# Five of the 196 source-side tiles of sums gathered row by row from the queues of SyncE and ScalarE

### What is the reference?

```python
h = jnp.maximum(_layernorm(x), 0.0)
agg = segment_sum(edge_weight[:, None] * (h @ w)[src], dst)       # layer 0
x = x + jnp.maximum(agg + b, 0.0)
h = jnp.maximum(_layernorm(x), 0.0)
hid = jnp.maximum(concatenate([h[dst], h[src], edge_attr], axis=1) @ W1 + b1, 0.0)
x = x + segment_sum(hid @ W2 + b2, dst)                           # layer 1
```

### Which lines change?

The last tile of groups 18, 31, 44 (SyncE) and 22, 41 (ScalarE) is no longer gathered by GpSimd. Its 128 rows of 192 bytes are loaded by 128 DMAs of one row each, whose start is read from a small table in SBUF into a register. After each chunk SyncE issues 16 rows and ScalarE 12 (8 in the last part of a tile), so that a tile takes 8 chunks on SyncE and 11 on ScalarE; SyncE's rows end with chunk 23 and ScalarE's with chunk 21. The five groups have buffers of their own. The table of row starts is made at the beginning with one transpose of TensorE, two operations of VectorE, and the waits for them. In the diff the tensor and semaphore declarations are left out.

```diff
+
+ROW_TILE, ROW_BYTES = GT - 1, 4 * D
+SP_GROUPS, ACT_GROUPS = (18, 31, 44), (22, 41)
+ROW_GROUPS = SP_GROUPS + ACT_GROUPS
+SP_ROWS, ACT_ROWS = 16, 12
...
+
+        def pool_tiles(phase, g):
+            return GT - (phase == 1 and g in rows_gathered)
+
+        def gathered_until(seq):
+            return 16 * sum(pool_tiles(*divmod(q, NG)) for q in range(seq % IN_FLIGHT, seq + 1, IN_FLIGHT))
+
+        def agg_slot(g):
+            return IN_FLIGHT + ROW_GROUPS.index(g) if g in ROW_GROUPS else g % IN_FLIGHT
+
+        agg_bytes = agg.rearrange("n d -> (n d)").bitcast(mybir.dt.uint8)
+
+        def gather_rows(eng, engine, g, first, count):
+            row = agg_src[:, agg_slot(g), ROW_TILE, :].bitcast(mybir.dt.uint8)
+            _, starts = nc.values_load_multi_w_load_instructions(
+                row_at[g:g + 1, first:first + count], engines=[engine],
+                skip_runtime_bounds_check_because="a node's id times a row's bytes: the table has a row for every id")
+            for p, start in enumerate(starts, first):
+                eng.dma_start(row[p:p + 1, :], agg_bytes[bass.ds(start, ROW_BYTES)].rearrange("(a d) -> a d", a=1))\
+                    .then_inc(rows_gathered[g], 16)
...
 
+            sp.wait_ge(row_at_ready, 1)
             sp.wait_ge(added1, 16 * NT)
...
                     load(nxt)
+                k, n = divmod(c, P // SP_ROWS)
+                if k < len(SP_GROUPS):
+                    gather_rows(sp, mybir.EngineType.SP, SP_GROUPS[k], n * SP_ROWS, SP_ROWS)
...
             pool.wait_ge(added1, 16 * NT)
-            for i in range(NT):
-                gather_agg(i)
+            for g in range(NG):
+                for t in range(pool_tiles(1, g)):
+                    gather_agg(g * GT + t)
...
             nc.vector.tensor_scalar(ident[:, :], count[:, 0:P], place[:, :], None, ALU.is_equal).then_inc(consts_ready, 1)
+            dve.wait_ge(ids_loaded, 16)
+            nc.vector.tensor_copy(row_cols[:, :], ids_all[:, :, 0, ROW_TILE]).then_inc(row_cols_ready, 1)
+            dve.wait_ge(row_cols_turned, 1)
+            nc.vector.tensor_scalar(row_at[:, :], ps_hid[0:NG, 0:P], float(ROW_BYTES), None, ALU.mult).then_inc(row_at_ready, 1)
             dve.wait_ge(lines_loaded, 16)
...
-            dve.wait_ge(ids_loaded, 16)
...
             def wait_gathered(seq):
-                dve.wait_ge(gathered[seq % IN_FLIGHT], 16 * GT * (seq // IN_FLIGHT + 1))
+                dve.wait_ge(gathered[seq % IN_FLIGHT], gathered_until(seq))
...
                 if g < NG:
-                    rows = agg_src[:, g % IN_FLIGHT, :, :]
+                    rows = agg_src[:, agg_slot(g), :, :]
                     wait_gathered(seq)
+                    if g in rows_gathered:
+                        dve.wait_ge(rows_gathered[g], 16 * P)
                     passed(nc.vector.scalar_tensor_tensor(out=rows, in0=rows, scalar=0.0, in1=cat[:, tiles_of(g), to_src],
                                                           op0=ALU.max, op1=ALU.add))
                     centre(seq, rows)
...
-
+                k, n = divmod(c, -(-P // ACT_ROWS))
+                if k < len(ACT_GROUPS):
+                    first = n * ACT_ROWS
+                    gather_rows(act, mybir.EngineType.Activation, ACT_GROUPS[k], first, min(ACT_ROWS, P - first))
+
+            act.wait_ge(row_at_ready, 1)
+            act.wait_ge(added1, 16 * NT)
             for g in range(NG + 1):
                 if g < NG:
...
         def _(pe):
+            pe.wait_ge(consts_ready, 2)
+            pe.wait_ge(row_cols_ready, 1)
+            nc.tensor.transpose(ps_hid[0:NG, 0:P], row_cols[:, :], ident[:, :]).then_inc(row_cols_turned, 1)
             pe.wait_ge(consts_ready, 3)
```

More of the change, by code:

```diff
@@ L71, in gnn_kernel @@
         row_all = sb("row_all", [P, NT], i32)
+        row_cols = sb("row_cols", [P, NG])
+        row_at = sb("row_at", [NG, P], i32)
         lines_i = sb("lines_i", [NG, GE], i32)
@@ L81, in gnn_kernel @@
         dense = work[:, 0:DENSE_SLOTS * 2 * CHUNK * D].rearrange("p (s k n) -> p s k n", s=DENSE_SLOTS, k=2)
-        agg_src = sb("agg_src", [P, IN_FLIGHT, GT, D])
+        agg_src = sb("agg_src", [P, IN_FLIGHT + len(ROW_GROUPS), GT, D])
         total = sb("total", [P, GT])
@@ L108, in gnn_kernel @@
         bias_filled, filled, out_spare_filled = sem("bias_filled"), sem("filled"), sem("out_spare_filled")
+        row_cols_ready, row_cols_turned, row_at_ready = sem("row_cols_ready"), sem("row_cols_turned"), sem("row_at_ready")
+        rows_gathered = {g: sem(f"rows_gathered{g}") for g in ROW_GROUPS}
         step = sem("step")
@@ L192, in gather_agg @@
             def gather_agg(i):
-                gather(1, i, agg, agg_src[:, i // GT % IN_FLIGHT, i % GT, :], 0)
+                gather(1, i, agg, agg_src[:, agg_slot(i // GT), i % GT, :], 0)
             def gather_x1(i):
```

### Where does the old version spend its time?

One profiled execution on the slowest core, in us unless ns is written; L12 is line 12 of the kernel. 1 busy time (PEld: TensorE's weight loads), 2 busy tenths in 40 slices (PEclk: granted clock), 3 DMA queues, 4 the chain that ended last, 5 costly groups with the idle time before them and its releaser, 6 DMA issues.

```text
span 1507.1 us, 9050 instructions
## 1 busy us (share of the span) xinstructions
PE 833.1 (55%) x2254; PEld 310.6 (21%) x2254; DVE 675.7 (45%) x1870; ACT 272.7 (18%) x674; POOL 1184.0 (79%) x984
## 2 busy tenths in 40 slices
PE   4777764655454645100000059889886766676764
PEld 1222221211111211000000023333332322222221
DVE  6767754354434353155555654444442332232231
ACT  1111111101001101022222312222221211121111
POOL 7788888888888888677777777888888888888875
PEclk9878886767667766655555558888887776786767
DMA  9722222222222222489999821222222222222221
GB/s 346 236 23 25 22 21 21 19 21 21 19 20 21 19 21 19 123 299 340 376 342 349 312 56 20 15 16 16 16 16 16 16 15 15 16 15 16 16 13 11
DMA packets 122764, 125.04 MB, mean 83 GB/s; under 512 B 94695, under 2 KB 104743, under 8 KB 122712
## 3 DMA queue, kind: packets, MB, share of 16 engines
q0 software_dynamic: 75264, 24.15, 19.2%
q1 hardware_dynamic: 47448, 100.31, 18.4%
HBM read 56.75 MB, written 67.63 MB: 83 GB/s over the span
## 4 chain that ended last, share of the span: by engine, by line
POOL 56%; DMA 17%; issue 17%; PE 7%; DVE 2%; ACT 1%; POOLq 0%; DVEq 0%
POOL out_rows L202 16%; POOL agg L202 16%; POOL cat L186 14%; POOL agg_src L186 11%; DMA out_rows<-work,row_all 8%; DMA agg<-work,row_all 7%; PE bank L451 4%; DMA agg_src<-agg,ids_all 1%; PE bank L445 1%; DVE work L293 1%; PE bank L466 1%; DMA cat<-x,ids_all 0%; DMA cat<-in_x,ids_all 0%; PE bank L503 0%; DVE var L281 0%
## 5 line engine op out<-in xcount | busy, mean ns | idle before, releaser
L451 PE MATMUL bank<-work,wh 128*48 128x512 f32 x392 | 263.8, 836 | 247.8 <-DVE wh L288 247.8
L202 POOL DMA_INDIRECT out_rows<-work,row_all x196 | 307.6, 1570 | 69.5 <-issue 58.2
L202 POOL DMA_INDIRECT agg<-work,row_all x196 | 307.2, 1568 | 63.8 <-issue 58.8
L293 DVE TENSOR_SCALAR work<-bank,dst_col 128x512 f32<-128x512 f32 x392 | 266.7, 743 | 105.0 <-PE bank L451 105.0
L445 PE MATMUL bank<-lines,ident 49*128 49x512 f32 x196 | 113.9, 664 | 259.1 <-DVE work L321 250.4
L451 PE MATMUL bank<-work,msg 128*48 128x512 f32 x392 | 249.1, 795 | 0.9 <-DVE msg L347 0.9
L186 POOL DMA_INDIRECT cat<-in_x,ids_all x196 | 192.1, 980 | 62.5 <-issue 49.4
L275 DVE TENSOR_REDUCE total<-cat 128x4 f32<-128x192 f32 x98 | 34.2, 349 | 454.3 <-DMA cat<-x,ids_all 231.2
L186 POOL DMA_INDIRECT cat<-x,ids_all x196 | 190.4, 972 | 59.7 <-issue 47.5
L186 POOL DMA_INDIRECT agg_src<-agg,ids_all x196 | 186.3, 951 | 61.2 <-issue 59.1
L381 ACT ACTIVATE sumT<-bank 48x512 f32<-48x512 f32 x98 | 57.8, 590 | 529.5 <-PE bank L451 529.5
(11 more groups left out here) (42 smaller groups left out, 627.0 us busy)
## 6 DMA issues: line engine op xcount, KB each, us to landing
agg<-bias_rows SPq DMA_DIRECT2D x28, 672.0 KB, 12.5
work<-in_x SPq DMA_DIRECT2D x28, 672.0 KB, 7.6
work<-agg SPq DMA_DIRECT2D x28, 672.0 KB, 8.8
x<-work SPq DMA_DIRECT2D x28, 672.0 KB, 4.6
out_rows<-work SPq DMA_DIRECT2D x28, 672.0 KB, 5.7
cat<-in_x,ids_all POOLq DMA_INDIRECT x196, 2.5
cat<-in_ea SPq DMA_DIRECT2D x49, 64.0 KB, 2.1
agg<-work,row_all POOLq DMA_INDIRECT x196, 3.1
```

The source lines that it names most:

```text
L202: pool.indirect_dma_start(to, bass.IndirectOffsetOnAxis(ap=row_all[:, i:i + 1], axis=0), tot_all[:, i, :], None, compute_op=ALU.add).then_ ...
L293: last = nc.vector.tensor_scalar(same[:, g % 2, t, :], ps_dst[g % 2][:, :], dst_col[:, g * GT + t:g * GT + t + 1], None, ALU.is_equal)
L451: last = nc.tensor.matmul(bank[0:D, :], left[:, g % 2, t, :], same[:, g % 2, t, :], start=t == 0, stop=t == GT - 1)
```

### How long did it take before?

| What | Value |
|---|---|
| median time of 3 runs | 1508.5 us |
| time of the profiled execution, and its span | 1509.25 us, 1507.1 us |
| second phase, first gather of `agg` to first gather of x1 (GpSimd) | 627.9 to 874.0 us |
| 680 to 760 us: busy GpSimd, VectorE, ScalarE | 60.5, 44.1, 21.9 of 80 us |
| 680 to 760 us: DMA busy share, bytes moved | 0.96, 352 GB/s (single slices of the phase reach 415) |
| SyncE's queue, wait for VectorE's sum before a chunk's store, second phase | 164.2 us in 28 waits |
| issue of one 64 KB load of edge features on SyncE | 0.368 us median of 49 |
| last dense store issued | 866.7 us |

### What was predicted before the run?

It took GpSimd's gathers to bound the second phase; 64 us lost in VectorE's loop, less catch-up and overlap of perhaps half at best, with GpSimd's gain hidden, gave 25 to 55 us slower: 1538 us, range 1502 to 1575 us.

### What happened to the run time?

Run time went up by 4.1%.

The kernel with the change takes 1570.87 us (median; 1570.47 to 1571.68) against 1508.86 us for the kernel before beside it: a ratio of 1.0409, 95% interval 1.0391 to 1.0427, so 62 us slower. The profiled execution has a span of 1569.5 us.

A forecast was written before the change was run, and what follows sets the result against it.

The forecast's parts named there:

- GpSimd bounds the second phase and five gathers are worth 6.3 us: Second phase: GpSimd's 196 gathers set the pace; taking five away saves 5 x 1.26 = 6.3 us, all on the path.
- a row costs about 0.4 us of its queue: SyncE's and ScalarE's queues: each one-row DMA with its register load takes about 0.4 us to issue.
- SyncE comes out about even: SyncE's queue, dense pass: 16 rows need 6.4 us more per chunk, against 164.2 / 28 = 5.9 us of waiting.
- ScalarE's rows in VectorE's loop are the limit: Between a chunk's ReLU and root: 12 rows add 4.8 us, so VectorE's loop loses 2.9 us in 22 chunks, 64 us.
- the 1.9 us to spare: VectorE's loop: its wait for gathers without the first long one, 51.4 us or 1.9 us per chunk, can absorb added time.
- perhaps half of the loss is caught up again: Dense pass: chunks after the last rows and overlap of ScalarE's rows with other waits return perhaps half the loss at best.
- the 8 us worked out from a faster DMA rate: Chunks after the last rows: six catch up about 1.3 us each, since 352 GB/s can rise to about 410.
- The strongest way to the other side: ScalarE's queue: a 192-byte row issues in 0.15 us or less, 12 fit into 1.9 us, the whole 6.3 us is gained: 1502 us.

### Why the prediction had the direction right and the size and the place wrong

The main cause: SyncE's queue, which issues every load and store of the dense pass, got 16 one-row DMAs and a register load more per chunk. Its work per chunk grew to 11.23 us where GpSimd's gathers had asked for a chunk every 8.28 us, and the last store of the dense pass, for which the third phase waits, came 63 us later. This is shown by a run with SyncE's rows alone, nothing on ScalarE: it took 1569.4 us against 1510.0, 59 us more. The whole change took 1570.9 us against 1508.9, 62 us more, and the two intervals overlap.

- **That GpSimd bounds the second phase and five gathers are worth 6.3 us: right.** With each of the five tiles filled by one DMA of 128 neighbouring rows instead of 128 DMAs, so without gathering them by node, the kernel took 1503.4 us against 1510.0, and the third phase began 6.1 us earlier. The whole change can't show this gain, since another loop ends last.
- **That a row costs about 0.4 us of its queue: too small for SyncE.** A row's issue is 0.32 us, and the load of the row starts takes 2.7 us for 16 rows, which makes 7.9 us per chunk where 6.4 were predicted. The load hardly grows with its rows: 2.3 us for 8 and for 12.
- **That SyncE comes out about even: this step failed.** By the prediction's own numbers 6.4 us against 5.9 left 0.5 us in each of 24 chunks, 12 us, and it put them at nothing. The free time was taken as 164.2 / 28 = 5.9 us per chunk, which counts the 14.9 us before the first chunk; without it, it is 149.3 / 27 = 5.5 us. Against this stand 7.9 us, which accounts for 2.4 of the 2.95 us lost per chunk; the chunk's own four DMAs, 0.3 us longer on average, and gaps between issues make up the rest. The queue never waited again in the steady part (22.7 us of waits in the phase, 15.2 of them before the first store and the rest before the last). The loop dismissed as even was the one that set the time. A run with 8 rows per chunk, whose queue needs 8.2 us, lost nothing (ratio 0.9992, 0.9983 to 1.0002); one with 12 rows needs 9.45 us and took 1526.8 us against 1510.7.
- **That ScalarE's rows in VectorE's loop are the limit and cost 2.9 us in each of 22 chunks: the mechanism is real, the place and the size were wrong.** With only ScalarE's two tiles moved, the kernel took 1532.9 us against 1510.0. ScalarE's root came 4.8 us after the chunk's ReLU, as predicted, but the chunks were only 9.75 us apart instead of 8.34, 1.4 us lost and not 2.9. The prediction charged VectorE with all of the 4.8 us. In a chunk of that run VectorE waited for only 3.5 us of them, because it does the chunk's three sums (1.7 us) in the meantime; 3.5 less the 1.9 us to spare is 1.6, near the 1.4 measured. In the whole change VectorE's waits for the root are there too (87.1 us, 8.0 before) and hide behind SyncE.
- **That perhaps half of the loss is caught up again: wrong.** Only the last three stores, after SyncE's last rows, came closer, 4.3 us apart instead of 7.3: 9 us of 71. That this is near the 8 us worked out from a faster DMA rate is luck. Two of the three stores came 3.1 and 1.2 us behind the one ahead, without a wait, because their sums were done and SyncE had no rows to issue in between; from 900 to 920 us the DMA engines moved 252 GB/s. Nothing else was given back, and so the forecast of 1538 us was 33 us short while its upper end, 1575 us, held. That the forecast lies near the 1532.9 us of ScalarE's rows alone is luck as well: it reckoned 64 us of loss where 22 x 1.4 = 31 came, and then took off about half.
- **The strongest way to the other side, that 12 rows fit into 1.9 us at 0.15 us each, did not come:** the rows of the change are at best 0.32 us apart on SyncE and 0.30 us on ScalarE, so that 12 take about 3.6 us.

A load of small transfers on the DMA engines is no part of it: their busy share fell from 0.92 to 0.77 between 640 and 860 us, and taking 256 of the 640 rows away (ScalarE's) left the loss whole.

The Trainium skill, "DMA: Bandwidth & Descriptors", section "Issuing engines are not separate DMA queues", says that starting DMAs from several engines saves only the sequencer time of starting them, "which is usually small relative to the DMA itself". For rows of 192 bytes this trace shows the unusual case: 128 of them need 128 x 0.32 = 41 us of a queue, where GpSimd's one indirect DMA for the tile needs 1.25 us of its engine. The transfers themselves are small beside it: the 256 rows that ScalarE issued took 0.1% of the 16 DMA engines' time between 620 and 940 us.

### What carries over to other kernels?

A queue that feeds a pipeline is a loop with a period of its own: add up what it issues per turn, register loads included, and compare it with the pace of the loop that sets the time now, leaving the first long wait out of its free time. Of several loops that a change loads, the slowest alone counts, so price each one before naming one, and don't sum them. Work taken from the bounding engine is a gain only as long as every queue that takes it over stays under that pace; here eight one-row DMAs per chunk did and twelve did not.

### What was not expected of the hardware?

- One instruction that loads row starts into SyncE's registers takes a median of 2.3 us for 8 or 12 values and 2.7 us for 16; the same load of 12 on ScalarE's queue took 1.0 us, in the run with ScalarE's rows alone. In the whole change SyncE's load is longest, 3.4 to 3.6 us, in the three chunks where the 672 KB load of `agg` ahead of it had issued in 0.46 instead of some 1.3 us. So part of its time may be a wait behind that load; no run separates the two.
- One-row DMAs with a start from a register are 0.32 to 0.33 us apart on SyncE. With a constant start most are as close (median 0.31 us), but from the sixth chunk to the 23rd one of the first two rows held the queue for 0.9 to 2.1 us. Whether a register load hides the same wait is open.
